# Last stage of a graph network: the first norm's scale and offset folded into the feed-forward weights, its unscaled rows transposed, the residual's scale one chunk later

### Which function is being tuned?

```python
def _layernorm(x, g, b, eps=1e-05):
    mu = jnp.mean(x, axis=-1, keepdims=True)
    var = jnp.var(x, axis=-1, keepdims=True)
    return (x - mu) * jax.lax.rsqrt(var + eps) * g + b
...
    attn = out.reshape(n, C) @ Wo + bo
    residual = x
    x1 = _layernorm(residual + attn, g1, b1)
    ffn = jax.nn.gelu(x1 @ Wf1 + bf1, approximate=False) @ Wf2 + bf2
    return _layernorm(x1 + ffn, g2, b2)
...
x = _layernorm(x + _L1_gnn_ref(...), axis=-1)
```

### Which lines change?

The transposes of the first norm's rows now read them before scale and offset. The scale g1 is multiplied once into the rows of the first feed-forward weight `wf1`, and the product of the weight with b1 is added once to `bf1`; b1 is also added once to the second bias `vec(1)`, which the residual gets. These three happen ahead of the first round, four small matmuls and three VectorE instructions, and GpSimd, ScalarE and TensorE wait for them. A small array `scale1` (g1 and b1 by partition) is loaded in addition. In the rounds, `first_norm` with its two VectorE instructions is gone. A new `gain` multiplies by g1 for the residual alone, in the round after, between `first_input` and `third_input`, and writes `y1_bf`; GpSimd adds `vec(1)` to it in place, also one round later than before.

```diff
--- before.py
+++ after.py
@@ -1535,6 +1535,7 @@
         wf2 = sb("f_wf2", [P, FF // P, C])
         bf1 = sb("f_bf1", [P, FF // P])
         vecs = sb("f_vecs", [P, 6, C])
+        scale1 = sb("f_scale1", [P, 2])
         own = sb("f_own", [P, 2, CH, W1])
         none = sb("f_none", [P, 2, CH, HEADS])
         chain = sb("f_chain", [P, 2, CH, W1])
@@ -1565,6 +1566,8 @@
         ps_r = pb("f_ps_r", [P, CH, C])
         ps_h = [pb(f"f_ps_h{i}", [P, 512]) for i in range(2)]
         w_in = sem("f_w_in")
+        offset_ok = sem("f_offset_ok")
+        folded = sem("f_folded")
         chain_ok = [sem(f"f_chain_in{i}") for i in range(2)]
         values_ok = [sem(f"f_values_in{i}") for i in range(2)]
         own_ok = [sem(f"f_own_in{i}") for i in range(2)]
@@ -1580,7 +1583,7 @@
         root_ok = [sem(f"f_root{i}") for i in range(3)]
         rstd_ok = [sem(f"f_rstdok{i}") for i in range(3)]
         y1_in = sem("f_y1in")
-        y1_ok = sem("f_y1ok")
+        y1_g_ok = sem("f_y1_g_ok")
         y1_bf_ok = sem("f_y1_bf_ok")
         y1_turned = sem("f_y1_turned")
         y1_t_ok = sem("f_y1_t_ok")
@@ -1608,6 +1611,7 @@
             sp.dma_start(wf2[:, :, :], a["wf2"].rearrange("(c p) n -> p c n", p=P)).then_inc(w_in, 16)
             sp.dma_start(bf1[:, :], a["bf1_t"]).then_inc(w_in, 16)
             sp.dma_start(vecs[:, :, :], a["vecs"].unsqueeze(0).broadcast_to([P, 6, C])).then_inc(w_in, 16)
+            sp.dma_start(scale1[:, :], a["scale1"]).then_inc(w_in, 16)
 
             def step(i, u):
                 c, pair, b, there = at_chunk(i, u, 3)
@@ -1631,7 +1635,8 @@
         @block.gpsimd
         def _(gp):
             gp.memset(half[:, :], -0.5)
-            gp.wait_ge(w_in, 80)
+            gp.wait_ge(w_in, 96)
+            gp.wait_ge(folded, 3)
 
             def root(n, i, u, k):
 
@@ -1660,18 +1665,17 @@
 
                     until(gp, stats_ok[2], c - 1, passed)
                     gp.tensor_tensor(x1_b2[:, b, :, :], x1_of(c), vec(5), ALU.add).then_inc(x1_b2_ok, 1)
-                c, pair, b, there = at_chunk(i, u, 1)
-                if there:
-                    until(gp, y1_ok, c + 1, passed)
-                    until(gp, stats_ok[1], c - 1, passed)
-                    gp.tensor_tensor(y1_bf[:, b, :, :], y1[:, b, :, :], vec(1), ALU.add).then_inc(y1_bf_ok, 1)
+                c, pair, b, there = at_chunk(i, u, 0)
+                if there:
+                    until(gp, y1_g_ok, c + 1, passed)
+                    gp.tensor_tensor(y1_bf[:, b, :, :], y1_bf[:, b, :, :], vec(1), ALU.add).then_inc(y1_bf_ok, 1)
             rounds(gp, step, first, last, 3)
 
         @block.vector
         def _(v):
             joined = Steps(v, join, 5)
             weighed = Steps(v, diff_ok, 5)
-            normed = [Steps(v, norm[0], CH + 2), Steps(v, norm[1], CH + 1), Steps(v, norm[2], CH + 2)]
+            normed = [Steps(v, norm[0], CH + 1), Steps(v, norm[1], CH + 1), Steps(v, norm[2], CH + 2)]
 
             def stats(n, ready):
                 for k in range(CH):
@@ -1752,27 +1756,30 @@
                     v.tensor_tensor(part[:, 1, :, :], chain_m, top[:, :, :], ALU.subtract)
                     weighed(v.tensor_tensor(part[:, 2, :, :], self_s, top[:, :, :], ALU.subtract))
 
-            def first_norm(i, u):
-                c, pair, b, there = at_chunk(i, u, 1)
-                if there:
-                    y1_v = y1[:, b, :, :]
-                    v.wait_ge(y1_in, c + 1)
-                    normed[0](v.tensor_tensor(y1_v, y1_v, vec(2), ALU.mult))
-                    v.tensor_tensor(y1_v, y1_v, vec(3), ALU.add).then_inc(y1_ok, 1)
+            def gain(i, u):
+                c, pair, b, there = at_chunk(i, u, 0)
+                if there:
+                    until(v, y1_in, c + 1)
+                    until(v, stats_ok[1], c - 1)
+                    v.tensor_tensor(y1_bf[:, b, :, :], y1[:, b, :, :], vec(2), ALU.mult).then_inc(y1_g_ok, 1)
 
             def step(i, u):
                 second_input(i, u)
                 joins(i, u)
                 first_input(i, u)
+                gain(i, u)
                 third_input(i, u)
                 weighs(i, u)
-                first_norm(i, u)
-            v.wait_ge(w_in, 80)
+            v.wait_ge(w_in, 96)
+            v.tensor_tensor(vecs[:, 1, :], vecs[:, 1, :], vecs[:, 3, :], ALU.add).then_inc(folded, 1)
+            v.wait_ge(offset_ok, 1)
+            v.tensor_tensor(bf1[:, :], bf1[:, :], ps_y[:, 0, 0:HID_STEPS], ALU.add).then_inc(folded, 1)
+            v.tensor_scalar(wf1[:, :], wf1[:, :], scale1[:, 0:1], None, ALU.mult).then_inc(folded, 1)
             rounds(v, step, first, last, 3)
 
         @block.scalar
         def _(act):
-            act.wait_ge(w_in, 80)
+            act.wait_ge(folded, 3)
 
             def scaled(n, dst, c, done, ks=range(CH)):
 
@@ -1829,7 +1836,12 @@
 
         @block.tensor
         def _(pe):
-            pe.wait_ge(w_in, 80)
+            pe.wait_ge(w_in, 96)
+            for n in range(HID_STEPS):
+                one = nc.tensor.matmul(ps_y[:, 0, n:n + 1], wf1[:, P * n:P * n + P], scale1[:, 1:2], start=True,
+                                       stop=True)
+            one.then_inc(offset_ok, 1)
+            pe.wait_ge(folded, 3)
 
             def step(i, u):
                 c, pair, b, there = at_chunk(i, u, 1)
@@ -1843,7 +1855,7 @@
                     one.then_inc(acc_turned, 1)
                 c, pair, b, there = at_chunk(i, u, 0)
                 if there:
-                    pe.wait_ge(y1_ok, c + 1)
+                    pe.wait_ge(y1_in, c + 1)
                     until(pe, y1_t_ok, c)
                     for k in range(CH):
                         one = nc.tensor.transpose(ps_y[:, k, :], y1[:, b, k, :], g.ident[:, :])
@@ -1950,6 +1962,7 @@
         "wq": w("L1_gnn_Wq"), "wk": w("L1_gnn_Wk"), "wv": w("L1_gnn_Wv"), "wo": w("L1_gnn_Wo"),
         "wf1": w("L1_gnn_Wf1"), "wf2": w("L1_gnn_Wf2"), "bf1_t": w("L1_gnn_bf1").reshape(FF // P, P).T,
         "vecs": np.stack([w("L1_gnn_" + k) for k in ("bo", "bf2", "g1", "b1", "g2", "b2")]),
+        "scale1": np.stack([w("L1_gnn_g1"), w("L1_gnn_b1")], axis=1),
     }
 
 
```

### What did one profiled run look like?

How to read it: one execution, slowest core, us unless ns; L and a number is a source line. 1 busy time by engine, 2 the same in 40 slices (tenths; PEclk the granted TensorE clock), 3 DMA queues, 4 the chain that set the end, 5 groups by cost and what they waited for, 6 DMA issues and landing times. The chain is left out here.

```text
span 5198.1 us, 102058 instructions
## 1 busy us (share of the span) xinstructions
PE 3757.7 (72%) x17661; PEld 2934.9 (56%) x17661; DVE 4106.2 (79%) x10871; ACT 1691.1 (33%) x4033; POOL 3662.2 (70%) x3821
## 2 busy tenths in 40 slices
PE   6777777777778777777666766767767676763887
PEld 4555555555555555555565655666656665662665
DVE  4888888888888888876588888888788888883887
ACT  4444444444444444435211111111111111111776
POOL 3777777777777777741577777777777777772676
PEclk8898888888898888889888888888888888886999
DMA  6665445454454444456677777777777777772221
GB/s 196 195 196 171 149 154 155 151 155 153 151 158 151 154 154 151 154 156 194 181 220 216 218 223 219 217 218 222 217 216 224 219 215 215 219 214 75 67 71 51
DMA packets 1040004, 914.02 MB, mean 176 GB/s; under 512 B 147571, under 2 KB 956199, under 8 KB 1039951
## 3 DMA queue, kind: packets, MB, share of 16 engines
q0 software_dynamic: 134992, 334.41, 23.0%
q10 hardware_dynamic: 439632, 340.91, 20.0%
q1 hardware_dynamic: 465327, 238.13, 15.8%
HBM read 516.21 MB, written 396.77 MB: 176 GB/s over the span
## 5 line engine op out<-in xcount | busy, mean ns | idle before, releaser
L612 POOL DMA_INDIRECT c_x<-table_f,c_idx x1664 | 1673.2, 1006 | 559.9 <-issue 507.0
L1185 POOL DMA_INDIRECT e_qv<-table_qv,e_idx x1664 | 1655.2, 995 | 526.2 <-issue 494.2
L771 PE MATMUL c_ps_s<-c_msg,c_hot 128*128 128x256 f32 x3328 | 1019.7, 460 | 481.6 <-DVEq L721 450.4
L771 PEld LDWEIGHTS c_ps_s<-c_msg,c_hot 128*128 128x128 f32 x3328 | 707.5, 223 | 750.3 <-DVE c_out L731 600.5
L1374 PE MATMUL e_ps_o<-e_rhs,e_hot 128*128 128x144 f32 x3328 | 661.9, 338 | 511.3 <-DVE e_out L1258 330.1
L1374 PEld LDWEIGHTS e_ps_o<-e_rhs,e_hot 128*128 128x128 f32 x3328 | 520.1, 218 | 640.2 <-DVE e_out L1258 589.0
L731 DVE SCALAR_TENSOR_TENSOR c_out<-c_out,same_block,c_ps_s 128x256 f32<-128x256 f32 x1664 | 785.8, 472 | 7.0 <-DMA table_sums<-c_out 6.5
L1258 DVE SCALAR_TENSOR_TENSOR e_out<-e_out,same_block,e_ps_o 128x144 f32<-128x144 f32 x1664 | 600.8, 361 | 219.8 <-DMA table_sums<-e_out 73.7
L1197 ACT ACTIVATE e_hot_t<-e_ps_t 128x512 f32<-128x512 f32 x416 | 247.4, 595 | 1170.1 <-PE e_ps_t L1344 1111.1
L1355 PE MATMUL e_ps_k<-e_keys,e_hot_t 128*128 128x128 f32 x3328 | 564.9, 326 | 3.6 <-DMA e_keys<-table_k 3.6
L624 ACT ACTIVATE c_hid<-c_ps_h 128x256 f32<-128x256 f32 x416 | 159.4, 383 | 1198.5 <-PE c_ps_h L751 1166.2
(11 more groups left out here) (237 smaller groups left out, 4588.7 us busy)
## 6 DMA issues: line engine op xcount, KB each, us to landing
table_sums<-c_out ACTq DMA_DIRECT2D x416, 512.0 KB
table_sums<-e_out ACTq DMA_DIRECT2D x416, 288.0 KB
e_keys<-table_k SPq DMA_DIRECT2D x1664, 64.0 KB
c_attr<-in_attr SPq DMA_DIRECT2D x1664, 4.0 KB
c_x<-table_f,c_idx POOLq DMA_INDIRECT x1664
e_qv<-table_qv,e_idx POOLq DMA_INDIRECT x1664
table_resets<-reset SPq DMA_DIRECT2D x8, 1664.0 KB, 7.4
e_reset<-table_resets SPq DMA_DIRECT2D x104, 128.0 KB
```

The source lines that it names most:

```text
L612: gp.indirect_dma_start(x_src[:, u % 4, k, :], None, g.f0, bass.IndirectOffsetOnAxis(ap=idx[:, h, c:c + 1], axis=0)).then_inc(gathered[u % ...
L771: last = nc.tensor.matmul(ps_s[u % 2][k // 2][:, W0 * (k % 2):W0 * (k % 2) + W0], hot[:, u % 2, k, :], msg[:, u % 2, k, :], start=True, st ...
L1185: gp.indirect_dma_start(qv[:, h, c, :], None, g.qv, bass.IndirectOffsetOnAxis(ap=idx[:, h, c:c + 1], axis=0)).then_inc(gathered[h][q], 16)
```

### How long did it take before?

| what | us |
|---|---|
| median of 3 runs (lowest to highest) | 5197.41 (5193.79 to 5198.24) |
| the profiled execution's own time | 5199.85 |
| its span | 5198.1 |
| VectorE busy over the span | 4106.2 (79%) |
| TensorE busy over the span | 3757.7 (72%) |
| GpSimd busy over the span | 3662.2 (70%) |
| ScalarE busy over the span | 1691.1 (33%) |
| 380 us of the last stage (4800 to 5180): TensorE, VectorE, ScalarE, GpSimd busy | 314.93, 315.61, 265.79, 252.75 |

### Faster or slower?

The edit cost 0.95% of the run time.

The changed kernel takes 5247.34 us (median; 5235.23 to 5250.36), the kernel before 5195.99 us beside it. The ratio is 1.0095, with a 95% interval of 1.0083 to 1.0107: slower by 0.8% to 1.1%, where 0.5% faster was forecast.

The account below looks back on a forecast made before the run. VectorE's loop was taken to bound the last stage: 15.2 - 3.2 + 0.7, or 12.7 us, plus 1.2 of collisions, 13.9 a round. Saving 1.3 us in some 22 rounds, or 28 us, gave 5171 us (5154 to 5188).

Parts of the forecast that it names:

- VectorE's own (12.7 us): Last stage: VectorE's loop of one round, 15.2 us less 3.2 taken away plus 0.7 for the new multiplication.
- the one through TensorE's product (12.1 us): Last stage: the round's loop through TensorE's product, forecast as hardly shorter than VectorE's, at 12.1 us.
- 1.2 us of collisions: Last stage: time a round given back as GpSimd's three wide additions, now without a wait between them, meet VectorE's joins.
- the three terms that it took away: End of VectorE's round: the wait for ScalarE (0.77 us), the multiplication (0.69) and the offset (1.80).
- the ring: Experiments' theory: GpSimd's y1_bf addition stands behind the third norm's root and two additions, in the round using it; 17.2 us.
- The folding ahead of the first round: Ahead of the last stage's first round: folding scale and offset into weights and biases, about 1.5 us once.
- a gain of 28 us: Whole kernel: 1.3 us less in some 22 rounds, the first and last being bound by fill and drain.
- the 13.9 forecast: Last stage: a round's length in us after the change, with 1.2 us for collisions included.
- The clock: Part of the experiments' rival: TensorE's clock makes the last stage's rounds long; no chance given.

### Why was the prediction wrong?

- **The main cause of the measured outcome.** The change moved GpSimd's addition that finishes the residual (`y1_bf`) one chunk later and left it last in GpSimd's round. Before, it was ready 12.8 us ahead of its use. Now VectorE needs it at the start of its next round, and it stands behind the third norm's root, which waits for VectorE's last statistics of the round, and behind two other additions of 1.27 us. VectorE waits for it in 24 of 25 rounds, 117.7 us in all, and a round takes 17.09 us instead of 15.11: 11.0 us of VectorE up to those statistics, 2.35 of the root, 3.75 of the three additions and 0.13 until VectorE starts again make 17.2 us in the round that was read. With that addition alone moved ahead of the other two, the kernel took 5190.6 us, 0.999 times the time before, where the changed kernel takes 1.0095 times; moved ahead of the root as well, 5182.0 us (0.9969). The same delay by one round in the kernel before, with no fold at all, took 5254.2 us (1.0114), and the fold without the delay took 5189.3 us (0.9981). So the delay together with the last place in the queue is both enough for the loss and needed for it.

- **The step that failed: what bounds a round after the change.** The prediction compared two loops, VectorE's own (12.7 us) and the one through TensorE's product (12.1 us), took the longer and put 1.2 us of collisions on it. The third, from VectorE's statistics through GpSimd's root and three additions and back to VectorE, was left out, though the change made it and the trace before has every term of it:

```profile
5049.82 0.68 DVE L1691 TENSOR_TENSOR f_pre<-f_ps_r,f_y_bf 128x512 f32<-128x512 f32 x1
...
5060.07 0.38 DVE L1682 BATCH_NORM_AGGREGATE f_stat<-f_raw 128x2 f32<-128x6 f32 x4 [0.15 <-DVE f_raw L1678]
...
5060.78 0.24 POOL L1641 TENSOR_SCALAR f_shift<-f_stat 128x4 f32<-128x4 f32 x1
...
5062.77 0.54 POOL L1646 TENSOR_TENSOR f_shift<-f_shift,f_rstd 128x4 f32<-128x4 f32 x1 [0.18 <-POOL f_rstd L1644]
```

  From the second norm's input to the last statistics VectorE took 10.6 us, and the change adds its multiplication in the middle, 0.7. The root was done 2.9 us after the statistics, and three additions of 1.27 us make 3.8. That is 18.0 us, an estimate on the high side, as two of these terms hold a hold-up that the change removes; 17.1 to 17.2 us came. Against 15.1 us, this sum says slower before anything is run.

- **The wait that the trace before did not show.** In it nobody waited for `y1_bf`. That told only that it had slack, not how much. The two rows that tell it are the end of the addition and the start of the VectorE instruction that reads the result:

```profile
5050.99 1.26 POOL L1667 TENSOR_TENSOR f_y_bf<-f_y,f_vecs 128x512 f32<-128x512 f32 x1
...
5065.01 0.68 DVE L1691 TENSOR_TENSOR f_pre<-f_ps_r,f_y_bf 128x512 f32<-128x512 f32 x1
```

  The slack was 5065.01 - 5052.25, or 12.8 us. Made one chunk later, the result comes a whole round of 15.2 us later against its use, so 2.4 us were missing, and a round grew by 2.0. VectorE's wait, 4.9 us a round, is larger than that, because VectorE's own work had become shorter.

- **The terms that were right.** VectorE's own work in a round was 12.4 us in the changed kernel, against the 12.7 that the prediction put down (the three terms that it took away add up to 3.26 us, which gives 12.6). Taking the scale, the offset and the wait ahead of them off the end of VectorE's round does help, once the ring is out of the way: that is the kernel with the addition ahead of the third norm's root, 5182.0 us (0.9969). With only the offset gone from the end of the round, as in the folded weights with the residual left in its old round, it took 5189.3 us (0.9981). The folding ahead of the first round, forecast at 1.5 us, took 2.5 us and fell into a wait for the first loads, so it does not show.

- **The size was wrong too.** The prediction put 1.2 us a round for collisions of VectorE with GpSimd's additions and a gain of 28 us. In the kernel that has the addition ahead of the third norm's root, no wait for the residual is left and the round is VectorE's own, 14.46 us instead of the 13.9 forecast. There three small instructions take 1176, 626 and 596 ns instead of 166, 186 and 159, together 1.9 us a round, and the gain is 16 us. In the kernel before, the one large collision, with the offset, cost 1.1 us. With that instruction taken away and the residual left in its round, the collision passed to the next in line: the joins' first two instructions took 678 and 1007 ns instead of 448 and 234.

- **The clock is not the cause.** TensorE's granted clock between 4850 and 5130 us was 0.96 before, 0.90 in the changed kernel, and 0.99 with the addition moved ahead of the other two, which changes nothing of TensorE's work. It was lowest where TensorE stood still longest: 59 of these 280 us in the changed kernel, 44 before, 50 with the addition moved. And even TensorE's product of a round that took 5.74 instead of 3.84 us was done 2.5 us before VectorE could start.

- The Trainium skill, "Perfetto Trace Analysis", section "Optimization Strategies", advises to optimize the engines that block the critical path when TensorE is idle waiting for others. In the changed kernel that was not enough: VectorE got 43 us less work and the time rose by about 50 us, since the block was an order of work and not its amount. With the addition moved ahead of the root, the same change of VectorE's instructions did shorten the time (0.9969), and so far the runs agree.

### What carries over to other kernels?

When a result in a software pipeline is moved one round nearer to its use, follow it through the queue of the engine that makes it: what stands ahead of it there, and does any of that wait for the engine that will use it? If so, a ring closes, and its length is a sum of durations that the old trace already has; compare it with the present round before counting the work that is saved. If the move is wanted, move the producer forward in its queue as well, ahead of the first instruction that depends on the end of the same round. Here that one placement was the difference between 1.0095 and 0.9969.

### What did the runs show of the hardware?

A wide fp32 addition of GpSimd (128x512, 1.27 us) holds up even a small VectorE instruction: one of 128x32, 166 ns on average in the changed kernel, where no such addition runs beside it, took 1176 ns on average in the kernel with the addition moved ahead of the third norm's root, where it comes 0.1 us behind one:

```profile
5005.93 1.27 POOL L1660 TENSOR_TENSOR f_y_bf<-f_y_bf,f_vecs 128x512 f32<-128x512 f32 x1
5006.05 1.18 DVE L1750 TENSOR_SCALAR f_none<-f_own 128x32 f32<-128x32 f32 x1
```

The Trainium skill, "SBUF — State Buffer", section "Summary: rules for kernel authors", says that where VectorE is in a 2-port mode or has two SBUF inputs while GpSimd reads SBUF, the second to issue fully blocks until the first is done. The trace agrees for both directions: this VectorE instruction ended 0.03 us after the addition, and an addition of GpSimd took 1.72 instead of 1.27 us behind a wide one of VectorE, which has two SBUF inputs. The VectorE instruction held in these rows has one SBUF input; which mode it ran in, no run here shows. VectorE's statistics, 0.87 us for four beside an addition as well as without one, and its additions that read PSUM, 0.69 us, were not held up. In the kernel with the addition moved ahead of the other two:

```profile
5007.50 1.28 POOL L1666 TENSOR_TENSOR f_x_bo<-x_all,f_vecs 128x512 f32<-128x512 f32 x1
5007.65 0.69 DVE L1695 TENSOR_TENSOR f_pre<-f_ps_r,f_y_bf 128x512 f32<-128x512 f32 x1 [2.30 <-POOL f_y_bf L1661]
5008.38 0.87 DVE L1682 BATCH_NORM_STATS2 f_raw<-f_pre 128x6 f32<-128x128 f32 x4
5008.73 1.28 POOL L1671 TENSOR_TENSOR f_x_b<-x_all,f_vecs 128x512 f32<-128x512 f32 x1
```
